# A selective scan whose input is filled by TensorE and whose products with C run on GpSimd, in quarters of the tokens

**Profile.** How to read it: one execution, slowest core, us unless ns; L and a number is a source line. 1 busy time by engine, 2 the same in 40 slices (tenths; PEclk the granted TensorE clock), 3 DMA queues, 4 the chain that set the end, 5 groups by cost and what they waited for, 6 DMA issues and landing times.

```text
span 719.7 us, 6502 instructions
## 1 busy us (share of the span) xinstructions
PE 535.1 (74%) x1612; PEld 294.4 (41%) x1612; DVE 533.9 (74%) x584; ACT 314.9 (44%) x418; POOL 256.9 (36%) x136
## 2 busy tenths in 40 slices
PE   0598888839738787777687876899987765999940
PEld 0132232313213233223232336599974653656630
DVE  6599989982789999989999984611325665877766
ACT  2255565433644454424544511310114233989931
POOL 4764545440055565625655620100010200554510
PEclk9999999999679889898998895555555555999975
DMA  7533333100000000000000002000000000000001
GB/s 215 158 102 111 117 109 117 59 0 0 1 0 0 0 0 0 0 0 0 0 0 0 0 0 59 1 0 1 0 1 0 1 0 1 0 1 0 0 0 30
DMA packets 26067, 19.51 MB, mean 27 GB/s; under 512 B 6914, under 2 KB 24258, under 8 KB 25666
## 3 DMA queue, kind: packets, MB, share of 16 engines
q1 hardware_dynamic: 24946, 16.15, 7.6%
q10 hardware_dynamic: 1104, 3.16, 1.5%
HBM read 10.37 MB, written 0.52 MB: 15 GB/s over the span
## 4 chain that ended last, share of the span: by engine, by line
issue 32%; DVE 16%; PE 13%; POOL 10%; ACT 1%; DVEq 0%; POOLq 0%
DVE arena L1121 8%; PE ps L808 8%; POOL hx L400 6%; POOL scanbufs L377 3%; DVE centered L1128 2%; PE ps L785 2%; DVE arena L1128 1%; PE ps L795 1%; PE ps L696 1%; DVE arena L1134 1%; PE ps L813 1%; PE ps L778 0%; DVE centered L965 0%; DVE stats L958 0%; ACT squares L409 0%
## 5 line engine op out<-in xcount | busy, mean ns | idle before, releaser
L377 POOL TENSOR_TENSOR scanbufs<-scanbufs,arena 128x1024 f32<-128x1024 f32 x32 | 122.3, 3823 | 141.5 <-ACT scanbufs L527 108.8
L1121 DVE TENSOR_TENSOR_SCAN arena<-arena,scanbufs 128x1024 f32<-128x1024 f32 x64 | 145.3, 2311 | 6.6 <-POOL scanbufs L377 4.5
L650 PE MATMUL ps<-blockdiag,features 128*128 128x512 f32 x128 | 78.2, 711 | 39.1 <-DMA arena<-arena 26.1
L689 PE MATMUL ps<-arena,sel 96*128 96x512 bf16 x128 | 43.3, 471 | 62.7 <-DVE arena L1128 48.9
L532 ACT ACTIVATE arena<-arena,Aneg 128x1008 f32<-128x1008 f32 x64 | 72.3, 1134 | 31.0 <-DVE arena L1121 30.9
L696 PE MATMUL ps<-arena,ident 128*128 128x512 f32 x128 | 73.7, 729 | 0.0
L527 ACT ACTIVATE scanbufs<-ps 128x1024 f32<-128x1024 f32 x32 | 32.7, 1023 | 93.2 <-PE ps L689 88.3
L400 POOL TENSOR_TENSOR hx<-arena,hx 128x512 fp32r<-128x512 f32 x32 | 41.2, 1289 | 80.7 <-ACT hx L625 80.7
L431 ACT ACTIVATE arena<-arena 128x1024 f32<-128x1024 f32 x32 | 33.8, 1057 | 64.4 <-DVE arena L1026 64.4
L650 PEld LDWEIGHTS ps<-blockdiag,features 128*128 128x128 f32 x128 | 32.1, 311 | 68.4 <-issue 41.8
L1277 DVE TENSOR_TENSOR arena<-arena,ps 128x512 f32<-128x512 f32 x64 | 43.9, 687 | 19.9 <-ACT arena L614 14.3
(11 more groups left out here) (209 smaller groups left out, 860.7 us busy)
## 6 DMA issues: line engine op xcount, KB each, us to landing
wsel<-arena SPq DMA_DIRECT2D x64, 128.0 KB, 2.2
arena<-in_points ACTq DMA_DIRECT2D x6, 512.0 KB, 3.7
arena<-in_WrT SPq DMA_DIRECT2D x1, 2048.0 KB, 7.9
w<-in_w SPq DMA_DIRECT2D x3, 512.0 KB, 5.2
arena<-in_x SPq DMA_DIRECT2D x1, 1024.0 KB, 5.0
arena<-in_points SPq DMA_DIRECT2D x2, 512.0 KB, 4.1
out_h<-h SPq DMA_DIRECT2D x2, 256.0 KB, 2.6
WglT<-in_WglT SPq DMA_DIRECT2D x1, 256.0 KB, 2.7
```

The lines of the kernel that those rows point to most:

```text
L377: pool.tensor_tensor(dBu[j], Bcopy[j], du[:, half * HALF:(half + 1) * HALF], ALU.mult)\
L650: pe.matmul(ps[:, b, :], features[:, j, b, tile * P:(tile + 1) * P], blockdiag[:, part, b].rearrange("p a c -> p (a c)"), start=(part == 0 ...
L689: mm = pe.matmul(ps[:, bank + q, :], sel[:, row, :], planes[:, half * HALF + q * BANK:half * HALF + (q + 1) * BANK], start=True, stop=True)
L1121: dve.tensor_tensor_scan(o, a, x, 0.0, ALU.mult, ALU.add).then_inc(sem(f"scanned{d}"), 1)
```

**Starting point.**

- median of 3 runs: 719.98 us (718.66 to 720.87)
- span of the profiled execution: 719.7 us
- TensorE matmul busy: 535.1 us (74%), 1,612 instructions
- VectorE busy: 533.9 us (74%), 584 instructions
- ScalarE busy: 314.9 us (44%), 418 instructions
- GpSimd busy: 256.9 us (36%), 136 instructions
- HBM read, written: 10.37 MB, 0.52 MB

**Reference program.**

```python
x, z = jnp.split(hidden_states @ W_in.T, 2, axis=-1)      # (32, 64, 128) each
x = silu(x)
x_dbl = x @ W_xproj.T                                      # 16 + 16 + 16 columns: dt_r, Bm, Cm
dt = softplus(dt_r @ W_dt.T + b_dt)
dA  = exp(einsum('bld,dn->lbdn', dt, A))                   # 16 states n, 128 channels d
dBu = einsum('bld,bln->lbdn', dt * x, Bm)
def step(h, inp):
    dA_t, dBu_t, c = inp
    h = dA_t * h + dBu_t
    return h, einsum('bdn,bn->bd', h, c)
y = scan(step) + D * x                                     # once forward, once on the flipped sequence
y = concatenate([y_f * silu(z), y_b * silu(z)], -1)
g = sigmoid((y.mean(axis=1) @ W_global.T + b_global) @ W_gate.T + b_gate)
out = (y * g[:, None, :]) @ W_out.T
```

**Patch.** The tokens are taken in quarters of 512, the states in fours. One pair of scans now covers four states of 256 tokens. TensorE makes delta*u*B in PSUM: delta*u is turned, so that tokens lie on the partitions, and is multiplied by diagonal 32x32 blocks that hold B, four rounds for each pair. The scan reads this from PSUM and writes to one of four buffers for each direction. GpSimd multiplies the results in place by C, which a DMA stores to DRAM and loads back onto all partitions, 1 MB for four states of a quarter. TensorE adds the products up, three pairs late, between the rounds of fills. ScalarE computes the decays in pieces of 504 elements for each state. Softplus, the transposes and B's diagonals for the next quarter are done during the one before. The routed weights go to a joint table in DRAM; half of them are gathered before the scan and half after it, since their space holds scan buffers.

```diff
--- before.py
+++ after.py
@@ -30,6 +30,12 @@
 ROUNDS = TOK // ROUND
 DI, NS, DR = 128, 16, 16
 HALF = TOK // 2
+QTOK = BANK
+QUARTERS = TOK // QTOK
+STATES = 4
+PAIRS = 2 * NS // STATES * QUARTERS
+QUADS = PAIRS // 2
+LAG = 3
 HB = B // 2
...
@@ -152,18 +160,12 @@
         VT = view(15 * K, [TOK], D)
         u = view(0, [TOK])
+        xdbl = view(2 * K, [TOK], 48)
         zg = view(17 * K, [TOK])
-        dtr = view(2 * K, [TOK], DR)
-        rest = view(4 * K, [TOK], 32)
         delta = view(19 * K, [TOK])
-        spa = view(6 * K, [TOK])
-        spr = view(8 * K, [TOK])
...
+        decay = [[view(4 * K + 4 * K * d + 2 * K * k, [4, STATES, P]) for k in range(2)] for d in range(2)]
+        Cwide = [view(12 * K, [STATES, QTOK]), view(15 * K, [STATES, QTOK])]
+        yz = [u, zg]
         ymean = view(21 * K, [2, B])
         g1 = view(21 * K + 64, [2, B])
...
@@ -193,21 +195,26 @@
...
+        late = wsel[:, 1].rearrange("p l g h -> p (l g h)")
+        hs = [[scanbufs[:, k, :] for k in range(4)], [late[:, k * K:(k + 1) * K] for k in range(4)]]
+        Bdiag = [late[:, 4 * K + k * 2 * K:6 * K + k * 2 * K].rearrange("p (j n r) -> p j n r", j=4, n=NS)
+                 for k in range(2)]
+        small = [x[:].rearrange("p t d -> p (t d)") for x in (h, centered, squares)]
+        duT = [small[0][:, k * QTOK:(k + 1) * QTOK].rearrange("p (j d) -> p j d", j=4) for k in range(2)]
+        du, spa = small[1][:, 0:QTOK], small[1][:, QTOK:2 * QTOK]
+        spr, Bturned = small[2][:, 0:QTOK], small[2][:, QTOK:QTOK + 4 * NS]
...
@@ -286,16 +298,45 @@
             sp.wait_ge(sem("routes_loaded"), 16)
             sp.wait_ge(sem("table_ready"), NL)
-            with sp.register("route") as reg:
-                with sp.Fori(0, GROUPS) as g:
...
+            sp.dma_start(joint, table).then_inc(sem("joint_stored"), 16)
+            sp.wait_ge(sem("joint_stored"), 16)
+            def gather(hf):
+                with sp.register(f"route{hf}") as reg:
+                    with sp.Fori(0, GROUPS // 2) as g:
+                        sp.reg_load(reg, routes[0:1, bass.ds(g + hf * (GROUPS // 2), 1)])
+                        e = sp.snap(reg, min_val=0, max_val=E - 1)
+                        sp.dma_start(wsel[:, hf, :, bass.ds(g, 1), :], joint[:, :, bass.ds(e, 1), :])\
+                          .then_inc(sem(f"routed_loaded{hf}"), 16)
+            gather(0)
+            def store_C(q):
+                qs = slice(q * QTOK, (q + 1) * QTOK)
+                sp.wait_ge(sem("xdbl_ready"), q + 1)
+                sp.dma_start(C_rows[:, qs], xdbl[32:48, qs]).then_inc(sem(f"C_stored{q}"), 16)
+            store_C(0)
+            for k in range(QUADS):
+                q, n = k // 4, k % 4
+                if k == 1:
+                    for x in range(1, QUARTERS):
+                        store_C(x)
+                if n == 0:
+                    sp.wait_ge(sem(f"C_stored{q}"), 16)
+                if k == 1:
+                    sp.wait_ge(sem("xz_done"), 2 * CHUNKS)
+                if k >= 2:
+                    for d in range(2):
+                        sp.wait_ge(sem(f"hC_ready{d}"), 2 * (k - 1))
+                sp.dma_start(Cwide[k % 2], C_rows[n * STATES:(n + 1) * STATES, q * QTOK:(q + 1) * QTOK]
+                             .unsqueeze(0).broadcast_to([P, STATES, QTOK])).then_inc(sem(f"C_wide{k % 2}"), 16)
+            sp.wait_ge(sem("y_done"), 2 * QUARTERS)
             load(w1[0:D], "w1", "moe_loaded")
             load(w1[D:P], "w1", "moe_loaded")
+            gather(1)
             for hf in range(2):
                 ts = HALF_TILES[hf]
...
@@ -363,19 +404,28 @@
                     low(i * 2 + (j + 2), j)
             for n in range(ROUNDS - 2, ROUNDS):
                 obstacle_part(n)
-            pool.wait_ge(sem("mamba_loaded"), 7 * 16)
+            pool.wait_ge(sem("sel_loaded"), 16)
             pool.tensor_copy(sel[:], sel32[:].unsqueeze(2).broadcast_to([96, 32, P])).then_inc(sem("sel_ready"), 1)
-            for half in range(2):
-                pool.wait_ge(sem("du_ready"), half + 1)
...
+            for i in range(PAIRS):
+                q, k, pr = i // 8, i // 2, i % 2
+                if pr == 0:
+                    pool.wait_ge(sem(f"C_wide{k % 2}"), (k // 2 + 1) * 16)
+                c = Cwide[k % 2].rearrange("p n (j t) -> p j n t", t=P)[:, 2 * pr:2 * pr + 2]
+                for d in range(2):
+                    x = hs[d][i % 4].rearrange("p (j n t) -> p j n t", j=2, n=STATES)
+                    pool.wait_ge(sem(f"scanned{d}"), i + 1)
+                    pool.tensor_tensor(x, x, c, ALU.mult).then_inc(sem(f"hC_ready{d}"), 1)
+                if 3 <= i % 8 < 7 and q + 1 < QUARTERS:
+                    n = (i % 8) - 3
+                    if n == 0:
+                        pool.wait_ge(sem("B_turned"), q + 1)
+                    ns = slice(n * STATES, (n + 1) * STATES)
+                    pool.tensor_tensor(Bdiag[(q + 1) % 2][:, :, ns, :],
+                                       eye32[:].unsqueeze(1).unsqueeze(1).broadcast_to([P, 4, STATES, 32]),
+                                       Bturned.rearrange("p (j n) -> p j n", j=4)[:, :, ns].unsqueeze(3)
+                                       .broadcast_to([P, 4, STATES, 32]), ALU.mult).then_inc(sem("Bdiag_ready"), 1)
             pool.wait_ge(sem("ffn_loaded"), 8 * 16)
...
@@ -485,53 +535,71 @@
...
+            def softplus(q):
+                act.wait_ge(sem("dt_done"), q + 1)
+                if q:
+                    act.wait_ge(sem("delta_ready"), q)
+                act.activation(spa, ps[:, 7, :], ACT.Abs, bias=bdt[:, 0:1]).then_inc(sem("sp_abs"), 1)
+                act.wait_ge(sem("sp_abs"), q + 1)
+                act.activation(spa, spa, ACT.Exp, scale=-1.0).then_inc(sem("sp_e"), 1)
+                act.wait_ge(sem("sp_e"), q + 1)
+                act.activation(spa, spa, ACT.Ln, bias=1.0).then_inc(sem("sp_ln"), 1)
+            def decays(k, d):
+                q, n4 = k // 4, k % 4
+                lo = 1 - d
+                if k >= 2:
+                    act.wait_ge(sem(f"scanned{d}"), 2 * (k - 1))
+                for n in range(STATES):
+                    dst = decay[d][k % 2][:, :, n, :].rearrange("p j (b l) -> p j b l", l=L)[:, :, :, lo:lo + L - 1]
+                    src = delta[:, q * QTOK:(q + 1) * QTOK].rearrange("p (j b l) -> p j b l", j=4, l=L)
+                    ins = act.activation(dst, src[:, :, :, lo:lo + L - 1], ACT.Exp,
+                                         scale=Aneg[:, d, n4 * STATES + n:n4 * STATES + n + 1])
+                ins.then_inc(sem(f"decay{d}"), 1)
+            def take_duT(q):
+                act.wait_ge(sem("du_turned"), q + 1)
+                if q >= 2:
+                    act.wait_ge(sem("filled"), 8 * (q - 1))
+                act.activation(duT[q % 2].rearrange("p j d -> p (j d)"), ps[:, 6 if q else 4, :], ACT.Copy)\
+                   .then_inc(sem("duT_ready"), 1)
...
+            decays(0, 0)
+            take_duT(0)
+            decays(0, 1)
+            for k in range(1, QUADS):
+                q = k // 4
+                if k % 4 == 0:
+                    act.wait_ge(sem("delta_ready"), q + 1)
+                for d in range(2):
+                    decays(k, d)
+                if q + 1 < QUARTERS:
+                    if k % 4 == 1:
+                        act.wait_ge(sem("B_done"), q + 2)
+                        if q:
+                            act.wait_ge(sem("Bdiag_ready"), 4 * (q + 1))
+                        act.activation(Bturned, ps[:, 6, 0:4 * NS], ACT.Copy).then_inc(sem("B_turned"), 1)
+                        softplus(q + 1)
+                    if k % 4 == 3:
+                        take_duT(q + 1)
             for a in range(2):
                 act.wait_ge(sem("gl_done"), a + 1)
...
@@ -670,81 +738,109 @@
...
+            def B_columns(q):
+                if q >= 2:
+                    pe.wait_ge(sem("duT_ready"), q)
+                elif q == 1:
+                    pe.wait_ge(sem("Bdiag_ready"), 4)
+                else:
+                    pe.wait_ge(sem("z_ready"), 3)
+                for j in range(4):
+                    at = q * QTOK + j * P
+                    mm = pe.matmul(ps[:, 6, j * NS:(j + 1) * NS], u[:, at:at + P], WxB[:], start=True, stop=True)
+                mm.then_inc(sem("B_done"), 1)
+            def dt(q):
+                if q == 0:
...
+            def add_states(i, n):
+                pr = i % 2
+                for d in range(2):
+                    x = hs[d][i % 4].rearrange("p (j n t) -> p j n t", j=2, n=STATES)
+                    if n == 0:
+                        pe.wait_ge(sem(f"hC_ready{d}"), i + 1)
+                    mm = pe.matmul(ps[:, 4 + d, pr * 2 * P:(pr + 1) * 2 * P].rearrange("p (j t) -> p j t", t=P),
+                                   ident[:], x[:, :, n, :], start=False, stop=False, skip_group_check=True)
+                    if n == STATES - 1:
```

(172 more changed lines are left out.)

152 lines of the change are left out of this document (20 added, 132 removed).

**After the run.** The edit cost 1.0% of the run time.

The changed kernel took 734.93 us (median of 4 runs, 726.98 to 739.31) against 720.42 us before. The ratio is 1.0104 (95% interval 1.0056 to 1.0152): slower by about 1%. Single executions of the changed kernel differ by how long TensorE had the low clock (mean granted clock 0.831 in the shortest, 0.814 in the longest); the ratio is formed from the two shorter ones, 726.98 and 730.56 us, while the profile is of the longest, 739.31 us with a span of 737.5 us.

The account below looks back on a forecast made before the run. TensorE was to bound the scan stage at 201 us instead of 218, saving 17 us; an earlier first scan saves some 10 and a dropped turn between halves 3. Together 30 us less: 690 us, range 666 to 714.

Parts of the forecast that it names:

- the new scan stage: Scan stage of the changed kernel, TensorE as longest engine: 201 us in all, 17 us saved.
- 32 pairs of 5.4: Scan stage: TensorE takes 5.4 us a pair with waits, 173 us for 32 pairs.
- 20 us for the quarters: Scan stage, TensorE: about 20 us for skip terms, dt, transposes and B columns.
- 8 us of lag: End of the scan stage: 8 us of lag after the pairs.
- the accumulations: TensorE's summing in each pair: 2,048 columns in two records per 512, at about 0.43 us each, cost 3.4 us.
- the fills: TensorE in each pair: 16 added records of 128 columns, 0.11 us each, 1.7 to 2 us.
- The first scan: Start of the scan stage: waits for one quarter's softplus only, bf16 planes vanish; some 10 us earlier than 200.57.
- The stage before: Scan stage of the kernel before, paced by VectorE: thirty-two times 6.82 us make 218 us.
- a turn between halves: Scan stage of the kernel before: one turnaround between halves of the tokens goes, 3 us saved.
- The strongest case against: Scan stage: narrow matmuls leave TensorE at the low clock, a pair about 8 us or more, 770 us; slower 0.15.
- GpSimd's 64 products: Scan stage: GpSimd takes 64 products of 128x1024 from VectorE, running beside scans that read PSUM; 4.7 us a pair.

**Why the prediction was wrong.**

**The main cause.** The change moved the pace of the scan from VectorE to TensorE, and then let TensorE wait for VectorE twice at each of the three turns from one quarter of the tokens to the next. In the profiled run the six waits take 17.6 us (3 x 3.7 for the skip terms D*x of the next quarter, 3 x 2.2 for the transposes of its delta*u), and at each of the six, during the wait or within 2 us of it, the clock fell to 1.2 GHz for 3.5 to 14 us. With the product with silu(z) moved before two scans and the transposes one pair later, with the same work, the kernel took 697.35 us: 0.9668 of the kernel before, where the change as made took 1.0104 of it. That is 4.4% of 720 us, about 31 us. With the waits kept but filled with useless matmuls the ratio was 0.9951, so about a third of the 4.4% is the clock alone. In the profiled execution the clock's part is larger by estimate: 20.8 us beside the 17.6 of the waits.

The Trainium skill, page "TensorE: Matmul & The Clock Gate", section "HAM oscillation — how this bites in real kernels", describes a kernel in which TensorE waits for a DMA between groups of matmuls, so that each group starts at the low clock. The trace agrees that a wait can be followed by the low clock, but here the waits are for VectorE, and some are shorter than the 3 to 5 us of the section's example: 2.21 us of idle time before the transposes, then four records of a fill in 0.80 us where they had taken 0.49. The measurement decides.

**The step that failed: TensorE's work was summed as if nothing stood between its parts.** The prediction gave the new scan stage 201 us: 32 pairs of 5.4, waits within the pairs included, 20 us for the quarters, 8 us of lag. From the first fill (195.24) to the last product with silu(z) (451.62) 256.4 us passed. Without the idle time (18.3) and what the low clock cost (35.3, an estimate: half of TensorE's busy time at the low clock) 202.8 us are left. The other 54 us had no term: 17.6 us for the six waits, 20.8 us for the low clock at or behind them, 11.2 us for the low clock at the start of the stage, and 4 us of other idle time and low clock. With the two moves the same stretch took 220.9 us (194.50 to 415.35). The diff showed the waits: the skip term waits for `y_done`, which VectorE gives only behind the two scans of its pair, and the transposes wait for `du_ready`, behind a sum and a product. That the clock would fall at them the diff did not show.

That the 202.8 us come so near to 201 is luck, since two of the parts were wrong. A pair is 5.92 us at the full clock, not 5.4, which makes 189.4 us, and 13 us are left for everything else, not 28. One of a pair's four rounds of fills (L807) and accumulations (L786) at the full clock:

```profile
223.41 0.49 PE L807 MATMUL ps<-wsel,h 32*128 32x128 f32 x4
223.83 0.70 PE L786 MATMUL ps<-scanbufs,ident 128*128 128x256 f32 x2
224.36 0.59 PE L786 MATMUL ps<-wsel,ident 128*128 128x256 f32 x2
224.89 0.49 PE L807 MATMUL ps<-wsel,h 32*128 32x128 f32 x4
```

A round takes 1.48 us, 0.42 until the accumulations begin and 1.06 until the next fills. So the fills cost 1.7 us a pair, as forecast, and the accumulations 4.2 us, not 3.4. The prediction took 0.43 us for a 512-column record. The row it named, four of them in 1.88 us, gives 0.47; in the kernel before, two such groups start 1.72 us apart (217.16 and 218.88 us), which is 0.43 each. But the accumulations are 256 columns wide now, and such a record takes 0.27 us (1.06 for four), not half of 0.43.

**The first scan was not earlier.** 10 us had been counted for it, and no row of the kernel before showed that size; it began at 199.96 us against 200.57. The timeline shows an order that took part of the gain back:

```profile
189.88 0.68 DVE L1183 COPY arena<-ps 48x512 f32<-48x512 f32 x1 [1.02 <-PE ps L746]
...
191.08 0.68 DVE L1193 TENSOR_TENSOR arena<-squares,centered 128x512 f32<-128x512 f32 x1
...
192.54 0.66 PE L776 MATMUL ps<-ident,centered 128*128 128x128 f32 x4 [2.70 <-DVE centered L1196]
...
195.24 0.80 PE L807 MATMUL ps<-wsel,h 32*128 32x128 f32 x4 [2.04 <-ACT h L578]
...
199.96 2.29 DVE L1233 TENSOR_TENSOR_SCAN scanbufs<-arena,ps 128x1024 f32<-128x1024 f32 x1 [6.28 <-PE ps L807]
```

The softplus had ended at 186.6 us, but VectorE copied the dt and C rows of the other three quarters out of PSUM first (the last at 189.88) and added up delta at 191.08, up to 4.5 us later than it could have. The transposes waited for it, and the first fills ran at 1.2 GHz, from 195.24 until the scan at 199.96. With the two moves and extra matmuls in TensorE's idle time there, the first scan came at 197.80 us, but the kernel took 700.34 us against 697.35 with the two moves alone. So no run shows a gain to be had at the start; VectorE's order there was not tested.

**The stage before was priced too low.** The kernel before was given 218 us for its states and 3 us for a turn between halves; measured were 231.8 us from the first scan to the last product with silu(z). With the right figure the forecast would have been some 11 us lower, and the miss larger.

**The strongest case against was the right mechanism at the wrong place.** It had narrow matmuls keep TensorE at the low clock all the time, 770 us. The fills alternating with accumulations of 256 columns did run at 2.4 GHz (four records in 0.49 us). Only at the start of the stage, where matmuls of 32 columns stood between the fills, was it as the rival had it: the clock was 0.50 from 200 to 210 us even with TensorE never idle, and 1.00 with 256-column matmuls in their place. Elsewhere the low clock came at waits, and behind some of the short groups of 16-column matmuls.

**What held.** GpSimd's 64 products took 2.36 us each beside scans that read PSUM, so moving the products off VectorE cost nothing there. C on all partitions by DMA, 16 times 1 MB, was never what GpSimd waited for: its idle time, 126.1 us, of which 45.1 lie before its first product, ended with a scan each time. The half of the routed weights that is gathered after the scan cost nothing either: from the last product with silu(z) to the first routed matmul 36.4 us pass (before: 37.5), and from there to the end both kernels take the same time, 249.5 and 249.8 us.

**What to carry to other kernels.**

When a change makes TensorE the longest engine, walk through its instructions in order and price each wait for another engine, since a sum of busy times holds only for an engine that never waits. Here each wait cost its length and, behind it, a stretch at half the clock. What TensorE waits for goes to the head of the other engine's queue, and what is not urgent (transposes for the next block) goes as late as its user allows: two such moves were worth 4.4% here. Where a short wait cannot be avoided, wide matmuls that nobody reads can be cheaper than idle time (from 1.0104 to 0.9951 of the kernel before).

**What the runs showed of the hardware.**

VectorE's sum of two SBUF operands, 128x512, took 0.68 us with GpSimd idle (191.08 us) and 2.50 us beside a GpSimd multiply (233.53 us): that began at 233.13 and ran 2.35 us, and the sum ended 0.55 us behind it. A scan with one operand in PSUM was not held up and did not hold GpSimd up, 2.29 and 2.36 us side by side. The Trainium skill, page "SBUF — State Buffer", section "SBUF: two separate sides", calls the pair of ports that the two engines share an exclusive lock, which an instruction of VectorE with two SBUF inputs has to take beside a GpSimd instruction that reads SBUF; the trace agrees, with 2.50 us in place of 0.68. It bears on the wait before the transposes: of the 3.92 us that VectorE took for the next quarter's delta and delta*u (2.50 + 1.42), about 2.5 us were spent behind GpSimd, since the same two took 0.68 and 0.69 us at the start. By these figures delta*u would have been there at about 234.9 us with GpSimd idle, before TensorE came to the transposes at 235.3, and the wait would not have arisen; that is an estimate, and no run tested it.

The clock also fell while TensorE was never idle: at 198.5 us in the kernel whose idle time before the first fills was taken up by extra matmuls, after fills and matmuls of 16 and 32 columns, and in the changed kernel at 323.5 us after a group of 16-column matmuls (321.1 to 322.1 us). Behind a group of the same kind at 260.5 us the clock stayed at 1.00. So an unbroken row of matmuls did not always keep the clock here; why it fell behind one group and not behind the other stays open.
